# Two-layer graph network on 100,000 nodes: the order in which SyncE issues the transfers of the first graph convolution

## The edit

SyncE's list for gcn1 is rewritten. Before the loop it loads XSL of step 0 and eight X tiles. Each half step of the loop then stores one output tile (as soon as VectorE has finished it) and loads the next tile into the X slot that this freed. The first half also loads XSL for the next step and stores HS of the step before; the second half stores MTG of three steps before. The shared helper `pairs` gets a parameter `late` that runs four of the steps after the loop rather than in it; only this caller uses it. No other engine's list changes.

```diff
--- before.py
+++ after.py
@@ -299,13 +299,14 @@
             for n in range(NG - 2, NG + 2):
                 step(n, n % 4, n // 4 + 1)
 
-        def pairs(eng, step, lag):
+
+        def pairs(eng, step, lag, late=0):
             for n in range(8):
                 step(n, n % 4, n // 4 + 1)
-            with eng.Fori(2, NQ // 4) as q:
+            with eng.Fori(2, NQ // 4 - late) as q:
                 for j in range(4):
                     step(4 * q + j, j, q + 1)
-            for n in range(NQ - 1, NQ + lag):
+            for n in range(NQ - 1 - 4 * late, NQ + lag):
                 step(n, n % 4, n // 4 + 1)
 
 
@@ -484,35 +485,45 @@
                         return last, tiles[x][0:LASTP, :, :].rearrange("p r c -> p (r c)")
                     return slab(table, n), tiles[x][:, :, :].rearrange("p r c -> p (r c)")
 
+                def load_node(t, x):
+                    rows_dram, rows_here = rows_of(t, x, x_g, X1, x_last)
+                    sp.dma_start(rows_here, rows_dram).then_inc(s_nl[x], 16)
+
+                def load_src(n, j):
+                    need(sp, s_row, s_row_at(n - 2, "x1"))
+                    held(sp)
+                    sp.dma_start(XSL[j % 2][:, :, :].rearrange("p k c -> p (k c)"), slab(xs_g, NQ - 1 - n)).then_inc(s_xsl[j % 2], 16)
+
+
                 def step(n, j, rounds):
-                    if not outside(n, NQ):
-                        need(sp, s_row, s_row_at(n - 2, "x1"))
-                        held(sp)
-                        sp.dma_start(XSL[j % 2][:, :, :].rearrange("p k c -> p (k c)"), slab(xs_g, NQ - 1 - n)).then_inc(s_xsl[j % 2], 16)
-                        for half in range(2):
-                            t, x = tile_at(n, j, half, 0)
-                            need(sp, s_nfin, t - 7)
-                            rows_dram, rows_here = rows_of(t, x, x_g, X1, x_last)
-                            sp.dma_start(rows_here, rows_dram).then_inc(s_nl[x], 16)
-                    m, i, _ = back(n, j, rounds, 2)
-                    if not outside(m, NQ):
-                        sp.wait_ge(s_nrm, s_nrm_at(m, "hs"))
-                        for h in range(2):
-                            held(sp)
-                            sp.dma_start(slab(hss_g, NG - 2 - 2 * m + h).rearrange("p (k c) -> p k c", c=C), HS[i % 2][:, :, h, :]).then_inc(s_hw[i % 2], 16)
-                    m, i, _ = back(n, j, rounds, 4)
-                    if not outside(m, NQ):
-                        sp.wait_ge(s_mt, m + 1)
-                        for h in range(2):
-                            held(sp)
-                            sp.dma_start(slab(ag_g, NG - 2 - 2 * m + h), MTG[i % 2][:, h, :, :].rearrange("p k c -> p (k c)")).then_inc(s_aw[i % 2], 16)
-                        for half in range(2):
-                            t, x = tile_at(m, i, half, 0)
+                    for half in range(2):
+                        t, x = tile_at(n, j, half, 4)
+                        if not outside(t, ND):
                             sp.wait_ge(s_nfin, t + 1)
                             rows_dram, rows_here = rows_of(t, x % 2, out_g, OB, out_last)
                             sp.dma_start(rows_dram, rows_here).then_inc(s_nw[x % 2], 16)
-
-                pairs(sp, step, 4)
+                            t, x = tile_at(n, j, half, -4)
+                            if not outside(t, ND):
+                                load_node(t, x)
+                        if not half and not outside(n + 1, NQ):
+                            load_src(n + 1, (j + 1) % 4)
+                        m, i, _ = back(n, j, rounds, 1)
+                        if not half and not outside(m, NQ):
+                            sp.wait_ge(s_nrm, s_nrm_at(m, "hs"))
+                            for h in range(2):
+                                held(sp)
+                                sp.dma_start(slab(hss_g, NG - 2 - 2 * m + h).rearrange("p (k c) -> p k c", c=C), HS[i % 2][:, :, h, :]).then_inc(s_hw[i % 2], 16)
+                        m, i, _ = back(n, j, rounds, 3)
+                        if half and not outside(m, NQ):
+                            sp.wait_ge(s_mt, m + 1)
+                            for h in range(2):
+                                held(sp)
+                                sp.dma_start(slab(ag_g, NG - 2 - 2 * m + h), MTG[i % 2][:, h, :, :].rearrange("p k c -> p (k c)")).then_inc(s_aw[i % 2], 16)
+
+                load_src(0, 0)
+                for t in range(8):
+                    load_node(t, t)
+                pairs(sp, step, 3, late=1)
                 for s in range(2):
                     sp.wait_ge(s_hw[s], 32 * last_round(s, 2, NQ))
                     sp.wait_ge(s_aw[s], 32 * last_round(s, 2, NQ))
```

## What the kernel has to compute

```python
edge_index = jnp.stack([src, dst])          # 50,000 edges, dst sorted; x is 100,000 x 64
h = jnp.maximum(_layernorm(x, axis=-1), 0.0)
x = x + _L0_gnn_ref(h, edge_index, ...)     # two edge convolutions with segment_max, two batch norms
h = jnp.maximum(_layernorm(x, axis=-1), 0.0)
x = x + _L1_gnn_ref(h, edge_index, W1, b1, W2, b2)

def gcn_conv(x, src, dst, deg_inv_sqrt, W, b):
    h = x @ W
    norm = deg_inv_sqrt[src] * deg_inv_sqrt[dst]
    msg = h[src] * norm[:, None]
    out = jax.ops.segment_sum(msg, dst, num_segments=x.shape[0])
    return out + b
# _L1_gnn_ref, src and dst with a self-loop for each node added:
h = jax.nn.relu(gcn_conv(x, src, dst, deg_inv_sqrt, W1, b1))     # 64 -> 128
out = jax.nn.relu(gcn_conv(h, src, dst, deg_inv_sqrt, W2, b2))   # 128 -> 64
```

## Baseline

| what | value |
|---|---|
| time, median of 3 | 3639.03 us (3633.49 to 3641.67) |
| the profiled execution's own time | 3645.27 us |
| its span in the profile | 3643.6 us |
| first and last write of OB (gcn1) | 1658.8 and 2586.1 us |
| VectorE busy, whole span | 2672.1 us (73%) |
| GpSimd busy, whole span | 2554.5 us (70%) |
| TensorE matmul busy, whole span | 2217.7 us (61%) |
| mean granted TensorE clock | 0.686 |

### One profiled run, no edit

How to read it: one execution, slowest core, us unless ns; L and a number is a source line. 1 busy time by engine, 2 the same in 40 slices (tenths; PEclk the granted TensorE clock), 3 DMA queues, 4 the chain that set the end, 5 groups by cost and what they waited for, 6 DMA issues and landing times.

```text
span 3643.6 us, 49487 instructions
## 1 busy us (share of the span) xinstructions
PE 2217.7 (61%) x9074; PEld 1044.0 (29%) x9074; DVE 2672.1 (73%) x6191; ACT 1297.8 (36%) x2406; POOL 2554.5 (70%) x2508
## 2 busy tenths in 40 slices
PE   5971115656565666546455455555678878788777
PEld 1210112222222333222222222222244444344443
DVE  7997778777766777768676776677677777777775
ACT  0003444333332333324443443444343334333333
POOL 4777777777766777768665655664377777777776
PEclk9995555666666666656787877888665666656665
DMA  1117864444444545434555555555322222222221
GB/s 40 25 24 249 289 220 125 127 127 121 127 114 75 79 78 76 79 77 99 109 107 107 109 103 106 113 102 102 90 63 61 61 60 60 58 59 60 56 55 21
DMA packets 359958, 347.58 MB, mean 95 GB/s; under 512 B 163898, under 2 KB 246125, under 8 KB 359880
## 3 DMA queue, kind: packets, MB, share of 16 engines
q1 hardware_dynamic: 284614, 272.64, 23.7%
q0 software_dynamic: 75264, 74.16, 18.9%
q10 hardware_dynamic: 2, 0.00, 0.0%
HBM read 194.66 MB, written 155.75 MB: 96 GB/s over the span
## 4 chain that ended last, share of the span: by engine, by line
POOL 25%; issue 18%; DVE 11%; DMA 6%; PE 5%; SPq 3%; ACT 2%; DVEq 1%; POOLq 0%; ACTq 0%
POOL GF L556 18%; POOL out L630 7%; DMA out<-OB 4%; SPq L502 2%; PE bank L1565 1%; PE bank L1557 1%; SPq L508 1%; DVE HN L1270 1%; DVE HS L1242 1%; DMA GF<-ag,eidx 1%; DVE lnn L1262 1%; DVE X1S L1215 1%; DVE lns L1236 1%; DVE X1S L1212 1%; ACT HTN L751 1%
## 5 line engine op out<-in xcount | busy, mean ns | idle before, releaser
L556 POOL DMA_INDIRECT GF<-e,eidx x784 | 768.0, 980 | 271.4 <-issue 225.5
L556 POOL DMA_INDIRECT GF<-ag,eidx x392 | 384.2, 980 | 176.3 <-issue 118.6
L556 POOL DMA_INDIRECT XD<-in_x,gidx x392 | 394.0, 1005 | 157.3 <-issue 124.1
L630 POOL DMA_INDIRECT out<-XD,sidx x392 | 412.9, 1053 | 129.2 <-issue 115.7
L556 POOL DMA_INDIRECT GF<-xx,gidx x392 | 404.8, 1033 | 119.5 <-issue 118.9
L1580 PE MATMUL bank<-ident,OT 128*128 128x128 f32 x392 | 85.1, 357 | 375.1 <-issue 300.0
L1277 DVE TENSOR_TENSOR OB<-bank,X 128x512 f32<-128x512 f32 x98 | 67.8, 692 | 218.0 <-DMA out<-OB 215.3
L1423 PE MATMUL bank<-ohc,ohp 128*128 128x392 bf16 x784 | 196.2, 337 | 27.4 <-DVE ohc L902 23.3
L1439 PE MATMUL bank<-ident,HP 128*128 128x128 f32 x196 | 54.7, 435 | 253.5 <-DVE HP L961 253.5
L1677 PE MATMUL bank<-HTD,gw 128*64 128x512 f32 x196 | 189.1, 1068 | 0.0
L1675 PE MATMUL bank<-HT,gw 128*64 128x512 f32 x196 | 189.1, 1067 | 0.0
(11 more groups left out here) (264 smaller groups left out, 6160.8 us busy)
## 6 DMA issues: line engine op xcount, KB each, us to landing
xx<-xxt SPq DMA_DIRECT2D x98, 272.0 KB, 4.4
e<-MT SPq DMA_DIRECT2D x196, 128.0 KB
xt<-in_x SPq DMA_DIRECT2D x97, 256.0 KB, 4.8
X<-in_x SPq DMA_DIRECT2D x97, 256.0 KB, 3.4
out<-OB SPq DMA_DIRECT2D x97, 256.0 KB, 3.6
hdp<-HDT SPq DMA_DIRECT2D x49, 256.0 KB, 3.1
xs<-GF SPq DMA_DIRECT2D x49, 256.0 KB, 3.1
m1p<-M SPq DMA_DIRECT2D x49, 256.0 KB
```

The costliest lines, as they stand in the source:

```text
L556: pool.indirect_dma_start(out=dest, out_offset=None, in_=table[:, :], in_offset=bass.IndirectOffsetOnAxis(ap=index, axis=0)).then_inc(land ...
L630: pool.indirect_dma_start(out=out[:, :], out_offset=bass.IndirectOffsetOnAxis(ap=sidx[:, NG - 1 - m, k:k + 1], axis=0), in_=XD[:, NG - 1 - ...
```

## Timing with the edit

New time over old: 0.9608, so faster.

| | before | after |
|---|---|---|
| median of 3, us | 3639.03 (3633.49 to 3641.67) | 3496.95 (3484.98 to 3504.97) |
| ratio, 95% interval | | 0.9608 (0.9561 to 0.9656) |
| span of the profiled execution, us | 3643.6 | 3502.9 |
| first to last OB of gcn1, us | 1658.8 to 2586.1 = 927.3 | 1662.1 to 2448.9 = 786.8 |
| one step of gcn1, mean (48.5 steps between these) | 19.1 us | 16.2 us |

The kernel is 142 us faster. The stage between the first and the last OB is 140.5 us shorter, which is the whole difference of the spans (140.7 us).

What follows compares the result with a forecast made beforehand. With nothing saturated, VectorE's loop in gcn1 was taken to be closed by a late output store: 3639 - 221 (store wait) + 20 (given back) = 3438 us, 8 times in 10 between 3410 and 3490.

Steps and rivals of the forecast that it cites:

- Main cause of the gain: First graph convolution (gcn1): VectorE's wait for the late output store vanishes in some 48 steps, 4.6 us each, 221 us.
- What was given back: gcn1: with the slack gone, some waits for ScalarE, TensorE and XSL show, 0.4 us a step, 20 us.
- Floor of the next limit: gcn1: VectorE's 14.0 us of work plus small gaps binds next, 15.4 us a step; behind it GpSimd, 14.5 us.
- 15.4 us a step: gcn1: the step once the store wait is gone, 20.0 - 4.6 us, VectorE's work plus its small gaps.
- the load of XSL: gcn1: issued about one step before use instead of nearly two; GpSimd's 3.8 us wait a step shouldn't reach the path.
- The rival: gcn1: later XSL load makes GpSimd late, each step waiting as before plus about 0.3 us; about 3655 us; chance of slower 0.03.

## Afterwards

### Why the prediction was partly right and where it failed

**Main cause of the gain: right.** The prediction said that VectorE's loop was closed by a store issued too late, behind the wait for HS and four other stores, and that the whole wait would go. It was 215.3 us in 48 steps before and nothing after, and the stage is 140.5 us shorter. Its size was put at 48 x 4.6 = 221 us, 6 us too much. With four OB slots and SyncE's order untouched, so that this wait alone was taken away, the kernel ran at 0.9617 of before, the change at 0.9608: VectorE's wait for the late store is the main cause, and its end is enough for the 142 us.

**What was given back: the term that failed.** The prediction allowed 0.4 us a step, 20 us, for waits that would show once the slack was gone, with no row behind that size. What came back was 75 us. VectorE's wait for ScalarE's square of the next tile rose from 28.8 us to 116.0 us, 87.2 us or 1.8 us a step; 14.3 us less busy time offset a part. That is why 142 us came instead of the forecast 201 us, and the time of 3496.95 us lies 7 us above the range. Naming ScalarE and TensorE among the engines that might show was not enough.

The chain could have been laid against the half step. It runs from HN over TensorE, which turns HN and only then makes the product of the tile before, to ScalarE, which turns this product into HTN and only then makes the square, and back to VectorE, which needs the square for the next HN. Before, it was mostly hidden behind the store wait, which stood once a step between the square and the instruction that reads it. With the square moved ahead of the hidden layer (HTN) in ScalarE's list, the changed kernel fell to 0.9368 of before, another 87 us, and the step to 14.1 us. The same move in the kernel before brought 39 us: the late store hid more than half of that limit.

**Floor of the next limit: put too high.** The prediction put VectorE at 14.0 us of work a step and GpSimd at 14.5 us, both from a stretch of 200 us taken as ten steps. The mean step before was 19.1 us, not the 20.0 us of the one step that was read, so the stretch holds 10.5 steps. Over the stage VectorE's work is 13.4 us a step, and GpSimd's with its issue gaps 13.3 us. With the loop cut, the step was 14.1 us, VectorE 94% busy, and GpSimd hardly waited, so 14.5 us was no floor of its own. The 15.4 us a step (20.0 less the 4.6 of the store) had carried over all of VectorE's other idle time as if it were fixed. Counted from the mean step, 14.7 us would have been left, 15.1 us with the allowance; 16.2 us came.

**XSL: right.** The prediction said that the load of XSL would lose lead and that this wouldn't reach the path. GpSimd's wait for it even fell with the change, from 160.4 us to 101.3 us. Loading XSL half a step earlier in the changed kernel brought nothing (0.9663 of before, against 0.9608), and the wait fell only to 88.6 us. The rival, in which the kernel gets slower through it, had no support in any run.

### What to carry to other kernels

When one wait is about to vanish, list the loops that it covers. For each engine that must answer within the same step, add up the chain through its in-order list and compare it with the new, shorter step; a fixed allowance for "small waits" sizes nothing. Look at what stands last in such a list: a part whose input is long ready and whose reader is the busiest engine belongs ahead of the parts that wait. And a wait that merely balances an engine's slack says nothing of lateness: here GpSimd's wait for XSL went from 101.3 us to 2.2 us when the step fell from 16.2 us to 14.1 us, and hardly moved when the load came earlier.

### What the hardware showed beside this

**TensorE's clock fell while its busy time rose.** In the stage the granted clock went from 0.78 before to 0.73 after, with busy time up from 492.5 us to 537.7 us for the same matmuls: the four matmuls of the product that HTN is read from took 2.08 us at a granted clock of 0.50, the lower level of 1.2 GHz, and 1.13 us at 1.00, the level of 2.4 GHz. Steps of the changed kernel (windows from one OB to another: stretch, length, busy PE, PEld, DVE, ACT, POOL, clock, DMA share, GB/s):

```profile
2041.55:2057.49 15.94, 11.38 (x46) 5.12 (x44) 12.69 (x26) 8.12 (x16) 13.33 (x13) 0.66 0.66 134
2057.49:2074.66 17.17, 12.80 (x50) 6.29 (x48) 13.78 (x26) 8.57 (x16) 13.18 (x13) 0.62 0.54 124
2074.66:2091.33 16.67, 10.38 (x54) 4.76 (x52) 12.69 (x26) 9.41 (x18) 10.90 (x11) 0.90 0.51 124
2091.33:2106.05 14.72, 9.27 (x45) 4.33 (x46) 13.37 (x26) 7.43 (x16) 10.93 (x11) 0.84 0.59 140
```

Low clock and long steps tend to go together, but the step of 16.67 us at 0.90 shows that it is no simple rule, and cause and effect aren't separated by any run here. The Trainium skill, "TensorE: Matmul & The Clock Gate", section "What's actually happening", says that the gate's share of pulses is set by how busy the array has been recently. The runs here don't settle that. With eight extra turns put in ahead of each turn of HN the clock rose from 0.73 to 0.81, but TensorE was busy for 64% of that longer stage against 68%; it was busy 53% at 0.78 before the change, and 63% at 0.90 with the square moved ahead.

**Two-input VectorE instructions stretch beside GpSimd's adds.** In the kernel with the square moved ahead, HN (a normalised node tile, written by VectorE from two inputs in SBUF) took 1255 ns on average where 691 ns is its shortest. The timeline shows one long case:

```profile
2014.97 2.49 POOL L625 TENSOR_TENSOR X<-X,bnrow 128x512 f32<-128x512 f32 x2
...
2016.41 1.61 DVE L1281 SCALAR_TENSOR_TENSOR HN<-xcn,lnn 128x512 f32<-128x512 f32 x1
```

GpSimd's adds end at 2017.46 us, and HN ends 0.56 us later, close to its length when alone. The Trainium skill, "SBUF — State Buffer", section "Who interferes with whom", says that a VectorE instruction with two inputs in SBUF contends with a GpSimd instruction that reads SBUF; this row agrees. In that kernel HN was busy 118.0 us in the stage where 94 times 0.69 us would be 65 us, and each of the 43 that were over 0.1 us longer than the shortest ran beside an add of GpSimd. So some 53 us (an estimate from these numbers) of what counts as VectorE's busy time, 649.6 of 688 us, are this.
